# Three kinds of long GpSimd instruction cut into shorter ones in a four-layer attention stack

**Trace summary.** The page is one execution under the profiler, slowest core; times in us unless marked ns, Lnnn a source line. Parts: engine busy times, 40 slices in busy tenths (PEclk is TensorE's granted clock), DMA queues, the critical chain, the costliest instruction groups (busy, mean ns, idle before and its releaser), DMA issues.

```text
span 934.1 us, 14998 instructions; the slowest of 8 cores (926.7 to 934.1 us)
## 1 busy us (share of the span) xinstructions
PE 700.8 (75%) x5526; PEld 378.1 (40%) x5526; DVE 657.1 (70%) x1561; ACT 526.3 (56%) x828; POOL 295.8 (32%) x290
## 2 busy tenths in 40 slices
PE   0376699999979978699964477465888666788877
PEld 0245333333323344366642235344233544355645
DVE  7868678888889658766858588765898552655452
ACT  4746268788758871447862367545477225345543
POOL 5856000000540306346744553544009231200000
PEclk9988689999989986657995557767699567677969
DMA  9100400000000035000020101300000600310000
GB/s 242 41 1 1 114 1 2 1 2 1 2 1 1 1 77 118 2 1 1 2 59 0 38 1 70 96 1 1 1 1 1 153 1 4 97 43 1 1 1 14
DMA packets 14723, 27.90 MB, mean 30 GB/s; under 512 B 1626, under 2 KB 10810, under 8 KB 14394
## 3 DMA queue, kind: packets, MB, share of 16 engines
q1 hardware_dynamic: 14650, 26.94, 11.0%
HBM read 26.62 MB, written 0.32 MB: 29 GB/s over the span
## 4 chain that ended last, share of the span: by engine, by line
PE 46%; DVE 28%; ACT 8%; issue 5%; POOL 5%; DVEq 4%; POOLq 3%; DMA 1%; ACTq 0%
PE ps L1283 8%; PE ps L1255 7%; PE ps L1231 6%; DVE mx L1903 6%; PE ps L1363 4%; PE ps L1144 3%; PE ps L1353 2%; PE ps L1152 2%; PE ps L1244 2%; DVE q L1793 2%; POOL xs L714 2%; DVE attn L2088 1%; DVE arena L2005 1%; DVE attn L1821 1%; POOL stk L804 1%
## 5 line engine op out<-in xcount | busy, mean ns | idle before, releaser
L1903 DVE TENSOR_REDUCE mx<-ps 128x1 f32<-128x1024 f32 x160 | 193.7, 1218 | 32.4 <-PE ps L1231 32.3
L940 ACT ACTIVATE work<-ps 128x512 f32<-128x512 f32 x320 | 185.9, 594 | 51.8 <-PE ps L1255 46.7
L1255 PE MATMUL ps<-arena 112*128 112x512 bf16 (+1 forms) x384 | 124.5, 359 | 3.3 <-ACT arena L958 2.2
L1283 PE MATMUL ps<-work,values 128*32 128x256 f32 (+2 forms) x1344 | 110.1, 400 | 0.8 <-ACT oT L966 0.5
L1231 PE MATMUL ps<-arena 112*128 112x512 bf16 x320 | 104.1, 414 | 7.3 <-DVE mx L1903 4.2
L1144 PE MATMUL ps<-weights,work 96*128 96x288 bf16 (+5 forms) x246 | 66.5, 437 | 15.7 <-DVE arena L2150 10.5
L1152 PE MATMUL ps<-ident,stk 128*112 128x128 bf16 x480 | 43.6, 265 | 36.5 <-DVE stk L1828 24.3
L1255 PEld LDWEIGHTS ps<-arena 112*128 112x128 bf16 x384 | 35.0, 99 | 82.3 <-issue 37.6
L1363 PE MATMUL ps<-identf,arena 128*77 128x128 f32 x320 | 55.7, 329 | 10.5 <-ACT arena L1053 8.4
L817 POOL TENSOR_TENSOR arena<-arena,mx 128x1232 f32<-128x1232 f32 x20 | 44.8, 2242 | 55.8 <-DVEq L2008 55.2
L958 ACT ACTIVATE arena<-ps 2x512 bf16<-2x512 bf16 (+2 forms) x44 | 30.6, 695 | 55.9 <-PE ps L1244 55.9
(11 more groups left out here) (234 smaller groups left out, 1420.4 us busy)
## 6 DMA issues: line engine op xcount, KB each, us to landing
arena<-in_wrows_dram SPq DMA_DIRECT2D x5, 648.0 KB, 7.3
stk<-in_wrows_dram SPq DMA_DIRECT2D x5, 648.0 KB, 10.1
bias_row<-in_bias_dram SPq DMA_DIRECT2D x2, 1584.0 KB, 12.3
arena<-in_wctxT_dram SPq DMA_DIRECT2D x2, 1296.0 KB, 8.8
sw_row<-weight_scales_dram SPq DMA_DIRECT2D x2, 864.0 KB, 4.9
weights<-in_wfc_dram SPq DMA_DIRECT2D x4, 432.0 KB, 9.0
sw_row<-weight_scales_dram SPq DMA_DIRECT2D x2, 720.0 KB, 5.4
arena<-in_wkvT_dram SPq DMA_DIRECT2D x2, 648.0 KB, 5.5
```

Of the source, the lines that this page charges most:

```text
L940: act.activation(probs[0:kn, slot, half * 512:(half + 1) * 512], ps[0:kn, half, :], ACT.Exp).then_inc(at.exp_done, 1)
L1255: ins = pe.matmul(ps[0:kn, half, (q % 2) * SQ:(q % 2) * SQ + w], kk[0:SK, h, k0:k0 + kn], qstk[0:SK, h, q0:q0 + w], start=True, stop=True)
L1283: ins = pe.matmul(ps[32 * q:32 * q + VW, 6, o0:o0 + SQ], value_columns(vals, kn, kt, units[i].block(q)[0]), probs[0:kn, slot, q * SQ:(q + ...
L1903: dve.tensor_reduce(mx[:, j, i, 0:1], src, AX.X, ALU.max).then_inc(at.pass1_free, 1)
```

**Old kernel.**

| | before |
|---|---|
| time, median of 3 runs | 953.78 us (947.41 to 954.32) |
| the profiled execution's own time | 935.95 us |
| its span, slowest core | 934.1 us |
| POOL busy | 295.8 us (32%), 290 instructions |
| DVE busy | 657.1 us (70%) |
| PE busy | 700.8 us (75%) |
| ACT busy | 526.3 us (56%) |
| chain that ended last, by engine | PE 46%, DVE 28%, ACT 8%, issue 5%, POOL 5%, DVEq 4%, POOLq 3%, DMA 1% |

**Reference program.**

```python
def quant_act(x):
    s = jnp.max(jnp.abs(x), axis=-1, keepdims=True) / 127.0 + 1e-08
    q = jnp.clip(_ste_round(x / s), -127.0, 127.0)
    return (q, s, jnp.sum(q, axis=-1, keepdims=True))

def quant_linear(q, s, qsum, w, b):
    ...
    qw = jnp.clip(_ste_round(w / sw[:, None]) + zw[:, None], -128.0, 127.0)   # the weight clip
    acc = jnp.einsum('bnk,ok->bno', q, qw) - qsum * zw
    return acc * (s * sw) + b                                                 # the bias
...
x = x + quant_linear(a8, sa, sma, wo1, bo1)          # self-attention's projection
...
x = x + quant_linear(a8, sa, sma, wo2, bo2)          # cross-attention's projection
h = layer_norm(x, ln3_g, ln3_b, 1e-05)
q8, s, sm = quant_act(h)
h = quant_linear(q8, s, sm, wfc1, bfc1)              # 288 -> 1152, the first feed-forward bias
h = jax.nn.gelu(h, approximate=False)
q8, s, sm = quant_act(h)
return x + quant_linear(q8, s, sm, wfc2, bfc2)       # 1152 -> 288
```

**Modification.** Four clips, one bias added to x and one feed-forward bias are issued as several instructions over the same elements. The operands, the order and the semaphores stay; each semaphore is raised by the last piece. `C` is 288 and `FF` is 1152. `POOL_CLIPS` is 12 rows in layer 0 and 6 in layer 1.

```diff
             def add_bias(n, nt, o0):
                 pool.wait_ge(scale_ready, q_group_base[n + 1])
-                pool.tensor_tensor(xs[:, 0:nt], xs[:, 0:nt],
-                                   bias_row[:, o0:o0 + C].unsqueeze(1).to_broadcast([P, nt, C]),
-                                   ALU.add).then_inc(xb_done, 1)
+                for t in range(nt):
+                    ins = pool.tensor_tensor(xs[:, t], xs[:, t], bias_row[:, o0:o0 + C], ALU.add)
+                ins.then_inc(xb_done, 1)
...
                 if k == 0:
-                    n = POOL_CLIPS[l]
                     pool.drain()
-                    pool.tensor_scalar(int_f1[l][:, 0:n, 0:C], raw_f1[l][:, 0:n], -128.0, 127.0, ALU.max, ALU.min)
+                    for r in range(POOL_CLIPS[l]):
+                        pool.tensor_scalar(int_f1[l][:, r, 0:C], raw_f1[l][:, r], -128.0, 127.0, ALU.max, ALU.min)
...
                         pool.wait_ge(wy_ready, 2 * g + k // 3 + 1)
-                        pool.tensor_scalar(int_rows(0, g)[:, k:k + 3, 0:C], raw_rows(0, g)[:, k:k + 3], -128.0, 127.0, ALU.max, ALU.min)
+                        for r in range(k, k + 3):
+                            pool.tensor_scalar(int_rows(0, g)[:, r, 0:C], raw_rows(0, g)[:, r], -128.0, 127.0, ALU.max, ALU.min)
...
                         else:
-                            pool.tensor_scalar(int_rows(1, g)[:, k:k + 2, 0:C], raw_rows(1, g)[:, k:k + 2], -128.0, 127.0, ALU.max, ALU.min)
+                            for r in (k, k + 1):
+                                pool.tensor_scalar(int_rows(1, g)[:, r, 0:C], raw_rows(1, g)[:, r], -128.0, 127.0, ALU.max, ALU.min)
...
                         pool.wait_ge(f1_done, g0 + step + 1)
-                        pool.tensor_tensor(ff[step % 4], ff[step % 4], bias_row[:, O_F1:O_F2], ALU.add).then_inc(f_in, 1)
+                        for k in range(3):
+                            w = slice(k * FF // 3, (k + 1) * FF // 3)
+                            ins = pool.tensor_tensor(ff[step % 4][:, w], ff[step % 4][:, w], bias_row[:, O_F1:O_F2][:, w], ALU.add)
+                        ins.then_inc(f_in, 1)
```

**Forecast.** The prediction took the kernel to be bound by chains through PE and DVE. Self-attention 6.5 us, bias on x 0.8 us, feed-forward and other clips nothing: about 7 us, 0.7%, so 946.5 us, range 938 to 954 us.

**Effect.** Faster: a run takes 0.71% less time than it did.

| | before | changed |
|---|---|---|
| times of the comparison, median | 950.6 us (937.51 to 954.32) | 930.98 us (930.62 to 932.4) |
| ratio, with 95% interval | | 0.9929 (0.99 to 0.9959) |
| span of the profiled execution | 934.1 us | 928.8 us |
| POOL busy | 295.8 us, 290 instructions | 308.1 us, 359 instructions |
| DVE busy | 657.1 us | 648.0 us |

By the ratio the change makes the kernel 0.7% faster. The ratio leaves out executions in which the cores of one die ran at a lower clock; the three times shown with the profile before (median 953.78 us) included such ones, which is why the two medians above lie further apart than the ratio. The size is known less well than the interval suggests: of the four times before, only 937.51 us lies near the profiled execution's 935.95 us. Nineteen later times of the kernel before ran from 936.06 to 947.18 us with a median of 941.92 us.

What follows compares the result with a forecast made beforehand.

Steps and rivals of the forecast that it cites:

- the main term: Layer 0's self-attention: an 8-column DVE operation's 6.33 us stall behind the 12-row clip goes, 6.5 us gained on the chain.
- the new wait: Layer 0's self-attention: two DVE operations wait up to 1 us each for a row's clip, about 1.5 us less gain.
- The clock's part: Layer 0's self-attention: granted clock falls after PE's idle time, PE's groups take 1.01 instead of 0.57 us, about 2 us.
- The bias on x: Layer 0: the DVE cast waits less than 1.53 us, its successor may wait; 0.4 us gained twice, 0.8 us together.
- The feed-forward: Feed-forward bias in thirds: each small DVE operation may meet the next third; no net gain, 0 to within 2 us.
- the five waiting tiles: Feed-forward: five DVE waits on the chain behind POOL, 1.39, 2.22, 1.40, 2.56 and 1.40 us.
- the step that failed: Clips at the start: they block DVE by at most 0.7 us, so splitting them changes nothing.
- the likeliest case: Whole kernel: changed time within 1% of the time before, chance 0.69.

**Why the prediction was right in direction and sum, and where it was not.**

**The main cause.** The kernel is 0.7% faster by the ratio (0.9929), because one VectorE operation on eight columns no longer stands still for 6.33 us behind GpSimd's 11.83 us clip of twelve weight rows, in layer 0's self-attention. With this clip alone issued row by row the kernel took 0.9905 of the time before, and from the clip to GpSimd's first addition of attention's result to x it took 92.5 us instead of 99.8; with all the rest of the change and this clip whole it took 0.9993, with 99.8 us there. The prediction named this stall, on the chain of PE, as the main term.

**Its size.** The prediction took 6.04 us of idle PE and 2 us of low clock, less 1.5 us of new waits: 6.5 us. It was 8.0 us for the whole of layer 0's self-attention with this clip alone, and 7.4 to 7.8 us between the clip and the end of attention, where less else differs. The term that was mis-sized is the new wait: the two VectorE operations wait for nothing (0.16 and 0.18 us), since a clip of one row lets them through in its middle. The clock's part was put a little low: from the start of the matmuls behind the stall, the same eight groups take 273.30 - 267.63 = 5.67 us before and 267.57 - 264.46 = 3.11 us after, 2.6 us. The granted clock fell (mean 0.85, 1.00 on both sides) after PE had been idle for 6.04 us, and pairs of matmuls over 512 columns took 0.85 instead of 0.43 us, twice the time, as at the lower of the two levels (1.2 instead of 2.4 GHz).

**Which operations wait.** The traces before and after agree with what was argued, that small VectorE operations wait for GpSimd's instruction while the reductions beside them do not: inside the 11.83 us clip those from PSUM keep their 1.21 us. The Trainium skill has the rule in "SBUF — State Buffer", section "Who interferes with whom": VectorE and GpSimd share one pair of SBUF ports; casts and `tensor_scalar` can take it, and an operation with two inputs in SBUF contends with a GpSimd instruction that reads SBUF, but `tensor_reduce` never does. The traces agree, with 6.33 us for a `tensor_scalar` and 2.22 us for a `tensor_tensor` on one column. The page says further that whichever starts first holds the pair for its whole instruction; with the whole clip that is so (its end at 267.20 us, the operation's at 267.23), with the clips of one row it is not (0.16 us in the middle of one), and the measurement decides.

**The bias on x.** Predicted: the operations wait for less, but two of them wait, 0.4 us gained each of two times. Measured: that mechanism, 0.76 us each over the two operations, in layer 0's two later norms. Behind the third norm all of it reached the next stage; behind the second the first operation of cross-attention came only 0.1 us earlier in the median of the cores (17.1 instead of 17.2 us after the bias began). At the third place, the start, it lost: GpSimd is late there, so that the cast and its successor meet the bias on x (0.63 and 0.69 us on one core where before they took 0.19 and 0.20), 0.9 us more, a part of what the start lost; with the clips at the start whole again, and this bias still by tiles, they took 0.19 and 0.20 us.

**The feed-forward.** Predicted: each of the small operations meets the next third, so no net gain, within 2 us. Measured: a gain of 1.9 us. The mechanism held in three of the five waiting tiles (0.72 + 0.87 us against 1.40 + 0.16). What the prediction left out is that the last third can be missed: where the operations begin 0.43 or 0.08 us after GpSimd, the next instruction is a reduction by the time the third third runs, and a whole third, 1.0 us, is saved, twice. The stretch became 85.7 to 83.1 us, 0.8 us of it by the bias on x; it stayed at 85.7 us in both runs without the thirds (the twelve-row clip alone by rows, or in four).

**The start: the step that failed.** Predicted: the clips at the start block VectorE by 0.7 us at most, so nothing. The argument looked only at how long GpSimd holds up VectorE, and not at how long GpSimd itself takes. A clip of one row takes 1.22 us against 1.03 us per row in a clip of three, fifteen rows took 19.0 instead of 15.5 us on the slowest core, and GpSimd, which was not on the chain there, now leads it. The start became 2.8 us longer; with the three-row clips put back there it was 54.0 us again (53.9 before the change) and the kernel took 928.58 instead of 930.98 us.

**Layer 1's self-attention: the same step.** The prediction said nothing of layer 1's clip of six rows, so it put it at nothing. The stretch became 1.5 us longer, 1.3 us of it behind the start of that clip (32.6 instead of 31.3 us to GpSimd's addition of attention to x). By rows the clip takes 7.32 instead of 6.01 us, GpSimd scales the next weights 1.3 us later, and VectorE, which needs them, waits up to 1.07 us. TensorE's transposes of the weights begin 18.0 us after the clip's start on all 24 cores of the three kernels with this clip by rows, also on the four where VectorE stood ready and waited 1.07 us. In the three kernels with it whole they begin after 16.7 us, or after 17.3 to 17.5 us on the nine cores where TensorE's clock was low behind a wait of 2.57 us (eight matmuls in 1.01 instead of 0.61 us). That was one core before the change, seven with layer 0's clip alone by rows, where the stretch took 152.2 us instead of 151.5, and one with it in four pieces. All 24 cores with this clip by rows showed the low clock there too, and why it fell on some cores after the same wait and not on others stays open. No kernel was run with layer 1's clip as its only changed part.

**The sum and the time.** Forecast: 0.76% under 953.78 us; measured: 0.71% (ratio 0.9929), inside 1%, which was the likeliest case; against the nineteen later times of the kernel before it would be 1.2%. That the sum came out right is luck, since misses cancelled: 1.5 us too little gain for self-attention (6.5 against 8.0), 1.9 for feed-forward and 0.7 for the bias on x, 4.1 us together, against 2.8 us at the start and 1.5 us in layer 1, 4.3 us of cost that was not foreseen. The time in microseconds missed: 946.5 us, range 938 to 954 us, was hung on the median of 953.78 us, though the profiled execution beside it took 935.95 us; 930.98 us lies below the range.

**What to carry to other kernels.**

A long GpSimd instruction is a trap for every small VectorE cast, `tensor_scalar` or two-input operation that falls in its time, so search the trace for VectorE operations of a few columns that take microseconds and end with a GpSimd instruction, and split that one. Split only there, and no finer than needed: each further piece cost 0.14 to 0.28 us here, four pieces of three rows were worth nearly as much as twelve (93.0 and 92.5 us from the clip to the end of attention, against 99.8), and where GpSimd itself is the last to deliver, splitting only costs (2.7 us at the start here, 1.3 us in layer 1). So before splitting, look at what waits for GpSimd's own end. Count a stall of TensorE at more than its idle time where the granted clock falls after it: here 6.04 us of idle time cost 7.4 to 7.8 us by the end of attention.

**What the runs showed of the hardware that was not expected.**

A GpSimd clip does not shut VectorE out for all its time. Two VectorE operations ran at 0.16 and 0.18 us about 0.6 to 1.0 us into a clip of one row that takes 1.17 us, in the changed kernel and in the one with only this clip by rows. Behind the start of a clip of three rows (3.09 us) VectorE was let through after 0.93 us (an operation from 16.21 to 16.96 us, the clip beginning at 16.03 us), and again after 0.93 us where the twelve rows were clipped in four instructions of three. But in that kernel an operation that came 2.36 us into a clip of three rows waited until its end, and one that came 5.53 us into the clip of twelve rows did too. GpSimd's additions, in contrast, held VectorE to the end of each piece in all the waits shown above. When within a clip the way is free was not measured.

GpSimd's time depends on the operation as much as on the size: in place, a multiplication and addition on 96 x 288 took 0.50 us, the clip of the same size into bf16 1.22 us (1.17 us and a gap), and an addition of two tensors on 128 x 288 0.79 us. Cut from 1152 to 384 columns, additions went from 2.62 to 3 x 0.995 us, 0.97 us apiece when they follow each other.
